# Transposes and group sums of a gated layer moved into the attention ahead of it, reciprocal moved from VectorE to GpSimd

### What is the reference?

```python
def _gated_bottleneck(x2d, conv_w, conv_b, gamma, beta, lin_w, lin_b):
    g = conv_w.shape[0]                                   # 64 groups of 4 features
    xc = jnp.einsum('ngf,gf->ng', x2d.reshape(n, g, 4), conv_w) + conv_b
    mean = jnp.mean(xc, axis=0)
    var = jnp.mean((xc - mean) ** 2, axis=0)
    xn = (xc - mean) * jax.lax.rsqrt(var + BN_EPS) * gamma + beta
    return jax.nn.gelu(xn, approximate=False) @ lin_w.T + lin_b

score_out = softmax(_gated_bottleneck(x2d, so_...))       # 256 wide
s_v_out, s_i_out = jax.lax.top_k(score_out, 32)
full = jnp.einsum('blc,co->blo', x, weight)
out_branch = full kept at s_i_out, times s_v_out, zero elsewhere
score_in = softmax(_gated_bottleneck(x2d, si_...))
s_v_in, s_i_in = jax.lax.top_k(score_in, 32)
x_sparse = x kept at s_i_in, times s_v_in, zero elsewhere
in_branch = jnp.einsum('blc,co->blo', x_sparse, weight)
return out_branch + in_branch + bias
```

### What was edited?

1. In the last two attention chunks of layer 1, PE also transposes the normalised rows of chunks 0 to 4 and makes the group sums of chunks 0 to 3; ScalarE copies both out of PSUM. The other chunks follow behind the attention. The transposed rows stay in SBUF, in the space of weights no longer in use (`homes`), and the loop reads them there: its own copy, transpose and evacuation of each tile are gone. The transposes read the rows where they are, with no copy of them first.
2. Each group-sum matmul writes 64 output rows, one half of the features each, in place of two accumulating 128 by 128 ones. The order of the groups is permuted to suit, on the host too.
3. The loop's first two tiles read the logits from PSUM, and the first tile's groups are activated ahead of the rest, by an instruction of their own.
4. The reciprocal of the sums is a power of -1 on GpSimd. VectorE no longer waits for the exponentials and no longer drains behind the reciprocal.
5. The last tile's subtraction, products and additions are done by VectorE. The output is stored in six pieces, the last of two tiles, in place of four of eight.

```diff
+            def transpose_rows(c):
+                pe.wait_ge(G["h_ready"], c + 1)
...
+                for k in range(KH):
+                    for t in range(CHUNK_TILES):
+                        mm = pe.transpose(rowsT_banks[c][k][:, t * P:(t + 1) * P], normed[:, c * 4 + t, k * P:(k + 1) * P], ident[:, :])
+                mm.then_inc(G["hT_ps"], 1)
+
+            def group_sums(c):
...
+                for k in range(KH):
+                    mm = pe.matmul(sums_banks[c][64 * k:64 * k + 64, :], conv_bd[:, k, :], rowsT[c][k], start=True, stop=True)
+                mm.then_inc(G["sums_ps"], 1)
+
+            def last_step(s, l, c, e, b):
...
+                scores(s, l, c, e, b, 0, False)
+                project_out(s, l, c - 1, 0)
+                if rows:
+                    transpose_rows(2)
+                scores(s, l, c, e, b, 1, False)
+                project_out(s, l, c - 1, 1)
+                weigh_values(s, c, b, 0)
+                if rows:
+                    group_sums(2)
+                    transpose_rows(3)
+                weigh_values(s, c, b, 1)
+                if rows:
+                    group_sums(3)
+                    transpose_rows(4)
+                for g in range(2):
+                    project_out(s, l, c, g)
...
             def chunk_step(s, l, c, e, b, ahead, nxt):
+                rows = l == 1 and not ahead
...
+                if rows:
+                    transpose_rows(0)
                 weigh_values(s, c, b, 0)
...
+                if rows:
+                    group_sums(0)
                 scores(s, l, c, e, b, 1, nxt)
...
+                if rows:
+                    transpose_rows(1)
                 weigh_values(s, c, b, 1)
...
+                if rows:
+                    group_sums(1)
```

ScalarE in the attention chunks, and VectorE in the loop:

```diff
                 for p in range(4):
                     exp(s, c, p)
...
+                if rows:
+                    evac_rowsT(2 * (c - CHUNKS + 2))
...
                 inverse(s, step, c, 0)
...
+                if rows:
+                    save_sums(2 * (c - CHUNKS + 2))
...
+                if rows:
+                    evac_rowsT(2 * (c - CHUNKS + 2) + 1)
                 inverse(s, step, c, 1)
+                if rows:
+                    save_sums(2 * (c - CHUNKS + 2) + 1)
...
-                dve.wait_ge(G["exp_ready"], t * 2 + 2)
-                if t >= 2:
-                    dve.wait_ge(G["in_scaled"], t - 1 + FIRST)
-                step.did(dve.reciprocal(inv_sum[e][:, :], exp_sum[:, :]))
-                dve.wait_ge(top_step, t * 16 + 16)
-                step.settle()
-                dve.sem_inc(G["top_ready"], 1)
```

GpSimd at the start of each tile of the loop:

```diff
+            def inverse_sums(t, e):
+
+                pool.wait_ge(G["exp_ready"], t * 2 + 2)
+                if not isinstance(t, int) or t >= 2:
+                    pool.wait_ge(G["in_scaled"], t - 1 + FIRST)
+                pool.tensor_tensor(inv_sum[e][:, :], exp_sum[e][:, :], minus_one[:, :], ALU.pow).then_inc(G["inv_ready"], 1)
```

More of the change, by code:

```diff
@@ L217, in build @@
         rows_out = [nc.dram_tensor(f"rows_out{b}", (ROUTED, DIM), F32, kind="Internal").ap() for b in range(BATCH)]
-        groups = big[:, :]
+        group_at = lambda c: slice((c + 4) % 8 * CHUNK, (c + 4) % 8 * CHUNK + CHUNK)
+        groups = [big[:, group_at(c)] for c in range(CHUNKS)]
         bn_parts = sb("bn_parts", [P, CHUNKS * 6])
@@ L223, in build @@
         bn_tmp = sb("bn_tmp", [P, 5])
[L225 to L230, removed]
+        homes = [w[:, i:i + CHUNK] for w in (kvqo[0], heavy_w, kvqo[1]) for i in range(0, w.shape[1], CHUNK)]
+        rowsT = [[homes[KH * c + k] for k in range(KH)] for c in range(CHUNKS)]
         work = [at(1280 + i * 512, 512) for i in range(2)]
@@ L240, in build @@
         minus_top = [sb(f"minus_top{i}", [P, 2]) for i in range(2)]
-        exp_sum = sb("exp_sum", [P, 2])
+        exp_sum = [sb(f"exp_sum{i}", [P, 2]) for i in range(2)]
+        minus_one = sb("minus_one", [P, 2])
         inv_sum = [sb(f"inv_sum{i}", [P, 2]) for i in range(2)]
@@ L364, in _ @@
                     load_picked(b + 2)
[L365 to L368, removed]
+            ends = [8, 16, 24, 28, 30, TILES]
+            for t0, t1 in zip([0] + ends, ends):
+                sp.wait_ge(G["x_new"], t1)
+                sp.dma_start(out_dram[:, t0:t1, :], x[:, t0:t1, :]).then_inc(out_done, 16)
+            sp.wait_ge(out_done, 16 * len(ends))
         @block.gpsimd
@@ L571, in _ @@
                     scales(c - 1)
+                    if l == 1:
+                        add_last_bias(c - 1)
                 add_out_bias(s, CHUNKS - 1)
@@ L574, in _ @@
                     scales(c)
+                    if l == 1 and c == CHUNKS - 3:
+                        add_last_bias(c)
                 if l == 0:
@@ L577, in _ @@
             gate_norm()
+            for c in range(CHUNKS - 2, CHUNKS):
+                add_last_bias(c)
             for e in range(2):
                 gate_tile(e, e)
-            with pool.Fori(1, TILES // 2) as i:
+            with pool.Fori(1, TILES // 2 - 1) as i:
                 step.enter(i - 1, 2)
@@ L667, in chunk_step @@
                     normalize(s, c * 4 + 8, c + 2)
+                if rows:
+                    evac_rowsT(2 * (c - CHUNKS + 2))
+                if rows and not nxt:
+                    for p in range(4, PAIRS):
+                        exp(s, c, p)
                 inverse(s, step, c, 0)
@@ L670, in chunk_step @@
                     evac_hT(s, c + 2)
-                for p in range(4, PAIRS):
-                    exp(s, c, p)
+                if rows:
+                    save_sums(2 * (c - CHUNKS + 2))
+                if not rows or nxt:
+                    for p in range(4, PAIRS):
+                        exp(s, c, p)
                 if ahead:
@@ L766, in _, with activate @@
                     chunk_step(s, l, step, CHUNKS - 2 + e, e, False, e == 0)
[L767 to L796, removed]
+            def activate(c, first=0, last=CHUNK):
+                cols = groups[c][:, first:last]
+                act.activation(cols, cols, ACT.Gelu, bias=bn_tmp[:, 4:5], scale=bn_tmp[:, 2:3]).then_inc(G["acts_ready"], 1)
             def save_logits(t, e):
                 act.wait_ge(G["logit_ps"], t + 1)
-                if not (isinstance(t, int) and t == 0):
-                    act.wait_ge(G["taken_ready"], t - 1)
+                act.wait_ge(G["taken_ready"], t - 1)
                 act.activation(work[e], mid[e][:, :], ACT.Copy).then_inc(G["work_ready"], 1)
@@ L817, in rest @@
             def rest(t, e):
-                act.wait_ge(G["top_ready"], t + 1)
+                act.wait_ge(top_step, t * 16 + 16)
                 act.wait_ge(G["part_added"], t)
-                for br in range(2):
+                for br in (1, 0) if isinstance(t, int) and t == TILES - 1 else (0, 1):
                     act.activation(taken[:, br * DIM:(br + 1) * DIM], work[e][:, br * DIM:(br + 1) * DIM], ACT.Exp,
@@ L847, in gate_tile @@
                     scale_in(t - 2, e)
-                if ahead:
+                if ahead and not (isinstance(t, int) and t == 0):
                     save_logits(t + 1, 1 - e)
@@ L851, in gate_tile @@
                     evac_sparse(t - 1)
[L853 to L862, removed]
+            for c in range(4, CHUNKS - 1):
+                evac_rowsT(c)
+                if c > 4:
+                    save_sums(c - 1)
+            save_sums(CHUNKS - 2)
             act.preload_act_table_set("gelu_and_others")
-            prepare_rows(0, 0)
-            evac_hs(0, 0)
+            evac_rowsT(CHUNKS - 1, range(1))
+            save_sums(CHUNKS - 1)
             act.wait_ge(G["bn_ready"], 1)
-            step.did(activate(0))
-            step.settle()
[L869 to L875, removed]
+            activate(0, 0, P)
+            activate(0, P, CHUNK)
+            for c in range(1, CHUNKS):
+                activate(c)
             act.preload_act_table_set("natural_log_exp_and_others")
@@ L884, in _ @@
             rest(TILES - 1, 1)
+            scale_in(TILES - 2, 0)
             scale_out(TILES - 1, 1)
             evac_sparse(TILES - 1)
-            for e in range(2):
-                scale_in(TILES - 2 + e, e)
         @block.vector
@@ L994, in chunk_step @@
                     queries_low(s, l, c + 2, e, 0)
+                if s is S[1] and not ahead:
+                    if not nxt:
+                        group_stats(1)
+                    group_stats(2 * (c - CHUNKS + 2))
                 divide(s, c, 1)
@@ L1243, in gate_tile @@
                     for br in range(2):
-                        cols = work[e][:, br * DIM:(br + 1) * DIM]
+                        cols = slice(br * DIM, (br + 1) * DIM)
+                        source = mid[e][:, cols] if t < 2 and r == 0 else work[e][:, cols]
                         if r:
                             dve.wait_ge(top_step, t * 16 + (4 * r + br - 1))
-                        dve.max(top8[:, r, br, :], cols).then_inc(top_step, 1)
```

(144 more changed lines are left out.)

91 lines of the change are left out of this document (37 added, 54 removed).

### Where does the old version spend its time?

The page is one execution under the profiler, slowest core; times in us unless marked ns, Lnnn a source line. Parts: engine busy times, 40 slices in busy tenths (PEclk is TensorE's granted clock), DMA queues, the critical chain, the costliest instruction groups (busy, mean ns, idle before and its releaser), DMA issues.

```text
span 771.8 us, 12107 instructions
## 1 busy us (share of the span) xinstructions
PE 590.8 (77%) x3215; PEld 341.4 (44%) x3215; DVE 525.5 (68%) x1775; ACT 418.7 (54%) x940; POOL 436.5 (57%) x512
## 2 busy tenths in 40 slices
PE   4689999977676389978679999866767776666762
PEld 3235444436543268855244454344334433333431
DVE  2758888746788761324527777534389999999993
ACT  2556766551534102323367677533777777777762
POOL 2715655445966777684826555551036666766664
PEclk9979999989978699989879999997989999999995
DMA  8700000000000011210000000000000010010101
GB/s 285 293 2 1 1 1 2 7 1 1 1 1 1 0 41 54 59 31 26 13 1 1 1 1 1 1 1 0 0 0 0 0 56 0 0 55 0 55 0 55
DMA packets 15792, 20.31 MB, mean 26 GB/s; under 512 B 2264, under 2 KB 14076, under 8 KB 15488
## 3 DMA queue, kind: packets, MB, share of 16 engines
q1 hardware_dynamic: 11656, 16.26, 6.2%
q0 software_dynamic: 3072, 2.13, 1.0%
q10 hardware_dynamic: 1016, 1.33, 0.5%
HBM read 16.54 MB, written 9.45 MB: 34 GB/s over the span
## 4 chain that ended last, share of the span: by engine, by line
PE 39%; issue 20%; POOL 17%; DVE 14%; ACT 6%; DMA 1%; POOLq 1%; DVEq 0%; ACTq 0%; SPq 0%
PE bank L1407 6%; POOL arena L524 5%; PE bank L1484 5%; PE bank L1468 4%; PE bank L1473 3%; POOL x L517 3%; POOL arena L531 3%; PE bank L1450 3%; DVE max L927 2%; POOL big L479 2%; PE bank L1401 2%; PE bank L1634 2%; PE bank L1697 2%; PE bank L1645 2%; PE bank L1555 2%
## 5 line engine op out<-in xcount | busy, mean ns | idle before, releaser
L1247 DVE MAX8 arena<-arena 128x8 f32<-128x256 f32 x256 | 95.5, 415 | 15.2 <-ACT arena L802 8.6
L1251 DVE MATCH_REPLACE8 arena<-arena 128x256 f32<-128x256 f32 x256 | 102.7, 409 | 0.0
L524 POOL TENSOR_TENSOR arena<-arena 128x512 f32<-128x512 f32 x32 | 40.7, 1273 | 68.8 <-ACT arena L822 68.8
L927 DVE TENSOR_REDUCE max<-bank 128x8 bf16<-128x512 f32 x128 | 79.1, 681 | 0.8 <-PE bank L1420 0.8
L1407 PE MATMUL bank<-arena,kvqo 128*128 128x512 f32 x128 | 63.3, 620 | 2.9 <-ACT arena L629 1.9
L1484 PE MATMUL bank<-kvqo,arena 128*128 128x256 f32 x256 | 61.3, 385 | 2.5 <-DVE arena L938 2.5
L620 ACT ACTIVATE arena<-x,shift,rstd 128x256 f32 (+1 forms) x64 | 33.2, 589 | 51.8 <-POOL shift L394 51.7
L1739 PE MATMUL bank<-gate_all,arena 128*128 128x256 f32 x128 | 44.2, 476 | 15.1 <-ACT arena L815 15.1
L458 POOL TENSOR_SCALAR arena<-big,logit 128x1024 bf16<-128x1024 f32 x16 | 45.4, 2849 | 15.2 <-PE bank L1565 12.4
L1484 PEld LDWEIGHTS bank<-kvqo,arena 128*128 128x128 f32 x256 | 47.3, 190 | 13.8 <-issue 7.6
L1726 PE MATMUL bank<-gate_all,arena 128*128 128x256 f32 x128 | 37.0, 413 | 16.6 <-ACT arena L828 16.5
(11 more groups left out here) (243 smaller groups left out, 1528.5 us busy)
## 6 DMA issues: line engine op xcount, KB each, us to landing
out<-x SPq DMA_DIRECT2D x4, 1024.0 KB, 4.4
x<-in_x SPq DMA_DIRECT2D x1, 3072.0 KB, 23.0
heavy_w<-in_heavy_w SPq DMA_DIRECT2D x1, 2048.0 KB, 11.4
arena<-rows_in SPq DMA_DIRECT2D x4, 257.0 KB, 2.8
x<-in_x SPq DMA_DIRECT2D x2, 512.0 KB, 9.5
kvqo<-in_kvqo SPq DMA_DIRECT2D x2, 512.0 KB, 9.1
kvqo<-in_kvqo SPq DMA_DIRECT2D x1, 1024.0 KB, 13.3
rows_out<-arena SPq DMA_DIRECT2D x4, 256.0 KB, 2.1
```

What stands on the lines that cost most here:

```text
L524: pool.tensor_tensor(taken, expw[e], taken, ALU.subtract).then_inc(G["taken_ready"], 1)
L927: dve.tensor_reduce(max16[:, t, :, 2 * m:2 * m + 2], quad[j % 4][:, :].rearrange("p (i r k) -> p i r k", i=4, r=2), AX_X, ALU.max).then_in ...
L1247: dve.max(top8[:, r, br, :], cols).then_inc(top_step, 1)
L1251: dve.match_replace(cols, top8[:, r, br, :], cols, FOUND).then_inc(top_step, 1)
```

### How fast was the old version?

| | us |
|---|---|
| median of 3 runs | 775.71 |
| profiled execution, own time | 773.64 |
| its span | 771.8 |
| VectorE busy (68% of the span) | 525.5 |
| PE busy (77%) | 590.8 |
| ScalarE busy (54%) | 418.7 |
| GpSimd busy (57%) | 436.5 |
| MAX8, 256 of them | 95.5 |
| MATCH_REPLACE8, 256 of them | 102.7 |
| VectorE busy in the 100 us from 600 to 700 | 96.58 |
| ScalarE, GpSimd, PE busy there | 73.88, 66.53, 71.10 |

### What was predicted before the run?

The prediction took a serial stage between attention and top-k loop, then VectorE for 32 tiles, to bound the kernel. Its terms, 18 + 5 + 11.5 + 4 = 38.5 us, took 775.7 to 737 us, 8 chances in 10 between 728 and 746.

### Faster or slower?

Change in run time: -4.9%.

The changed kernel takes 736.75 us (736.24 to 738.00, four runs) where the kernel before took 775.27 us in its four runs beside it (773.01 to 775.89). The ratio is 0.9511, with a 95% interval of 0.9487 to 0.9534: 38.5 us less.

The account below looks back on a forecast made before the run.

Parts of the forecast that it names:

- The stage ahead of the top-k loop: Attention end to statistics: attention about 5 us longer, then 5.5 us in place of 28.7 behind the last rows; 18 saved.
- From the statistics to the first MAX8: Before the loop: without copies, activations queued ahead and saved logits, about 3.5 us for 8.6; 5 us saved.
- The loop: Top-k loop: without VectorE's reciprocal and drain (0.36 us) a tile takes 5.77 us; 11.5 us saved over 32 tiles.
- The end: After the loop: VectorE's shorter chain for the last tile and a quarter-size last store save some 4 us.
- The way to a slower kernel: ScalarE's evacuations stretch attention by 25 us or more, GpSimd's power lifts a tile to 6.5 us: 778 us; slower 0.03.

### Why the prediction held, and where it was off

**The main cause** of the 38.5 us, from 775.27 to 736.75 us, is in two places. Ahead of the top-k loop, the time from the last row maximum of the attention to the first MAX8 fell from 68.4 to 45.7 us: of the eight chunks' transposes and group sums only the last chunk's still wait for the last rows, the sums take less of PE, and the loop's first logits are ready sooner. In the loop, each of 32 tiles went from 6.13 to 5.76 us, 11.8 us in all, because VectorE lost the reciprocal and the drain behind it.

The prediction was 737 us, the measured time is 736.75, and the gain of the medians was 38.5 us, as forecast. So close a match is partly luck: the runs of the changed kernel lie 1.8 us apart and those of the kernel before 2.9, and two deviations of the traces, an end that gave 1.4 us more than forecast and a start 3.2 us later, point in opposite directions. What can be judged is the terms, each within 0.3 us but the last. They follow by the profiled executions. In two of the steps the reason given was only a part of the cause, and the last term was sized too small.

**The stage ahead of the top-k loop, forecast 18 us, measured 17.9.** The step was: the attention gets 5 us longer, since PE takes some 10 us of new work and half of it falls into gaps, and behind the last rows one chunk's chain of 5.5 us stands in place of 28.7. Measured from the start of the last rows' normalising to the start of the aggregate, the statistics took 6.8 us for 29.7, 22.9 less (by the prediction's own ends, the end of both, 5.8 us for 28.7). The attention ahead of them was 5.0 us longer (34.7 us for 29.7), for 9.6 us of new work; 0.5 us of the 5.0 stayed when that work was taken out of it again, and go with a new order of PE's products in the last chunk. What the step did not see is that the place in the attention brings only a part. With all transposes and group sums put back behind the attention the kernel took 741.7 us: the place is worth 4.9 us, in the medians and in the traces up to the aggregate. With PE in addition held back until the last chunk's rows were ready, as it had been before, it took 747.3 us: the start without this wait is worth another 5.6 us (6.6 in the traces up to the aggregate). The rest, 6.4 of the 17.9 us, is form: a group sum of 1.08 us in place of 1.88, and no copy ahead of the transposes, so that PE's first one started 1.5 us behind the rows in place of 4.6. These two were not run apart.

**From the statistics to the first MAX8, forecast 5 us, measured 4.8.** The step was that copies, the activations queued ahead and the saving of the logits go from this way. 9.0 us became 4.2. In the trace of the kernel before ScalarE saved the first logits behind seven activations of 5.03 us together; in the changed kernel VectorE reads the logits from PSUM and starts when PE has made them. No run puts one of these parts back alone.

**The loop, forecast 11.5 us, measured 11.8.** The step was: the reciprocal and its drain cost VectorE 0.36 us a tile, and a power on GpSimd fits into time in which it waits anyhow. With the reciprocal alone put back on VectorE the kernel took 749.5 us, 12.7 us more, and the loop 196.9 us, as before the change (196.2). But the forecast took the reciprocal's removal to be enough by itself, and it is not: made alone in the kernel before, it brought 6.4 us in all, and 7.3 us in the loop of the profiled execution (188.9 us for 196.2). There VectorE waited four times, 3.9 us together, for logits that ScalarE saved late. ScalarE had waited up to 2.1 us for PE's transposes of the rows, while PE's granted clock stood at 0.50, 1.2 GHz. In the changed kernel the clock falls to 0.50 in the loop too, but ScalarE no longer waits there for transposes of the rows, since the loop reads rows transposed and kept earlier, and VectorE is busy 184.40 of 184.40 us. That the kept rows give this second share is read from the waits; no run shows it alone.

**The end, forecast 4 us, measured 5.4.** This is the term that was mis-sized. The way from the last MATCH_REPLACE8 to the issue of the last store fell from 7.9 us (758.38 to 766.32) to 5.4 (727.13 to 732.53), 2.5 us by the two traces. The way from the issue to the end of the span fell from 5.5 to 2.6 us, 2.9 us. With four equal stores in place of six the kernel took 738.3 us, 1.6 us more, and its way from the issue to the end was 2.3 us longer. VectorE's chain for the last tile was not run alone, so its 2.5 us are read from the traces only.

The four terms add up to 39.9 us. The profiled execution after the change started them 3.2 us later than the one before, since PE's granted clock was 0.50 for 1.00 in a stretch of layer 0's routing that the change does not touch, which leaves the 36.7 us between the spans.

The way to a slower kernel that the prediction named, ScalarE's copies stretching the attention by 25 us and the power lifting a tile to 6.5 us, did not come: the stretch was 5.0 us and a tile takes 5.76 us. Its 778 us was added up wrong as well: 20 us more in the attention and 23.5 more in the loop on top of 737 give 780.5.

### What carries over to other kernels?

A gain that is written down to one part of a change should be asked of each part: of the 17.9 us gained up to the end of the statistics, moving the work under the attention brought 4.9, an earlier start 6.6, and a cheaper form 6.4. In a loop that one engine fills, a small operation and its drain on that engine can count in full: here 0.36 us in each of 32 tiles. An engine beside it can take the operation, but the shorter tile holds only if the other engines still deliver in time, and that has to be so at PE's lower clock as well.

### What did the runs show of the hardware?

- PE's granted clock fell to 0.50 in the middle of a steady loop. In the kernel with the power alone, at 640 to 642 us, it came behind a stretch in which PE worked 0.70 of 2 us (638 to 640 us) and 1.43 of 2 us before that. At 698 to 700 us PE worked 0.77 of 2 us behind 1.45, and the clock stayed at 1.00. In four falls ScalarE's copy of the transposes came late, and 3.6 us behind that copy VectorE ended a wait of 0.9 to 1.1 us: the engine that shows the wait is not the one that was slow.
- A power on GpSimd took 0.58 us for one value a partition, 0.71 for two and 1.04 for four: small, but growing with the values.
- Two MAX8 of 256 values took 0.76 us from PSUM and 0.75 us from SBUF, so the save into SBUF ahead of them was not needed for their speed.
